# First node pass and attention merged into rounds, agg gathered onto r, Gram diagonals, x2 + h2 summed on VectorE

### What does this kernel compute?

```python
h = maximum(layernorm(x), 0)
score = sum(h[src] * h[dst], -1)                     # first layer: attention per dst
a = softmax of score over the edges of one dst
agg = segment_sum((h @ W_conv + b_conv)[src] * a[:, None], dst)
o = agg + relu(h @ W_res + b_res)                    # r = relu(...)
x2 = x + (o - mean(o)) * rsqrt(var(o) + eps) * gamma + beta   # mean and var over all nodes
h2 = maximum(layernorm(x2), 0)                       # second layer
m = gelu(gelu([h2[src], h2[dst], edge] @ W_m1 + b_m1) @ W_m2 + b_m2)
boxes = segment_sum(m, dst)
out = x2 + h2 + gelu(gelu([h2, boxes] @ W_c1 + b_c1) @ W_c2 + b_c2)
```

### Which lines change?

The loops of the first node pass and of attention become one loop of rounds on each engine: a round does a pair of node steps and a pair of edge groups that lag by three rounds, and three rounds have edges only. Both halves share one Newton chain for the inverse deviations, and the PSUM banks are divided anew (a node's transposed h and r share two banks; an edge group's transposed h and r share one). The products 2 agg r and agg squared are no longer formed on VectorE and ScalarE: TensorE multiplies agg by r and by itself, and the diagonals of the two products are summed at the end. GpSimd does all scatters of agg and then all gathers, which accumulate onto the `src` half of r, loaded beforehand; the result is stored back, and `edge_agg` and its later addition go. The sum of x2 and h2 in the second pass moves from GpSimd to VectorE.

```diff
+LEAD = 3
+EDGES_ONLY = (9, 16, 23)
+AS = 6
-PUTS_AHEAD = 36
...
+        ROUNDS = LEAD + PAIRS + 2
+        def agg_gathered(i):
+            return max(0, min(G, 3 * i - 29))
...   SyncE, second pass
+            def load_src_r(g0, g1):
+                for g in range(g0, g1):
...
+                    Y_st.done(sp, g - AS)
+                    sp.dma_start(rows(agg_ring[g % AS][0:p, :]), side(edge_r[g][0:p, :], 1)).then_inc(R_ld.of(g), 16)
             def stash_agg(g0, g1):
...
-                    sp.dma_start(edge_agg[g][0:p, :], agg_ring[g % RS][0:p, :]).then_inc(Y_st.of(g), 16)
+                    sp.dma_start(side(edge_r[g][0:p, :], 1), rows(agg_ring[g % AS][0:p, :])).then_inc(Y_st.of(g), 16)
...
-                due = min(G, max(stashed, a - 1 - G + PUTS_AHEAD))
+                due = min(G, stashed + AS)
+                load_src_r(loaded, due)
+                loaded = due
+                due = max(stashed, agg_gathered(i))
                 stash_agg(stashed, due)
...   GpSimd
+            def gather_add(to, table, idx, signal):
+                A.indirect_dma_start(to, None, table[:, :], bass.IndirectOffsetOnAxis(ap=idx, axis=0),
+                                     bounds_check=limit, compute_op=ALU.add).then_inc(signal, 16)
...
-            for n in range(PUTS_AHEAD):
+            for n in range(G):
                 put_agg(n)
-            for s in range(S):
-                add_h2(s)
-                n = PUTS_AHEAD + s
-                if is_group(n):
-                    put_agg(n)
-                if n == G:
-                    G_p.all_done(pool, G)
-                if is_group(n - G):
-                    gather_agg(n - G)
...
+            G_p.all_done(pool, G)
+            for g in range(G):
+                gather_agg(g)
             for g in range(G):
-                if is_group(g + 2):
-                    add_agg(g + 2)
                 add_x(g)
-                if is_group(g + ahead):
-                    gather_agg(g + ahead)
...   VectorE, the merged loop
+            for t_ in range(ROUNDS):
+                steps = node_pair(t_)
+                edges = edge_pair(t_)
+                for s, n in zip(steps, edges):
+                    if s is not None:
+                        center(s)
                     if is_group(n):
                         edge_center(n)
                     if is_group(n - 2):
                         edge_weight(n - 2)
...
+                    invert_round(t_, 0 if new_steps else 2 * R, 2 * R + ER * len(new_edges),
+                                 max(new_steps, default=-1), max(new_edges, default=-1))
+                for s, n in zip(steps, edges):
+                    if s is not None:
...
+                        relu_scale(h_, h_, dstat(3, s, p), A_h)
                     if is_group(n):
                         edge_score(n)
-                    if is_group(n - 4):
-                        edge_agg_r(n - 4)
                     if is_group(n - 2):
                         edge_scan(n - 2)
...   VectorE, second pass
+            def add_h2(s):
+                p = nodes_of(s)
+                here = xb[s % XB][0:p, :]
+                dve.wait_ge(B_h.sem, B_h.after(s))
+                V.tensor_tensor(here, here, xc[s % CS][0:p, :], ALU.add).then_inc(B_y.sem, 1)
...
                     relu_scale(t_, t_, dstat(3, s, p), B_h)
+                for s in pair:
+                    add_h2(s)
...   TensorE
-                T.matmul(bank_sum[:, EW:2 * EW], twos[0:p, :], ragg[n % 2][0:p, :], start=False, stop=False)
-                pe.wait_ge(E_asq.sem, E_asq.after(n))
-                T.matmul(bank_sum[:, EW:2 * EW], ones[0:p, :], aggsq[n % 2][0:p, :], start=False, stop=(n == G - 1))\
-                 .then_inc(E_stat.sem, 1)
+                for k in range(2):
+                    two = here[:, k * P:(k + 1) * P]
+                    T.matmul(bank_sum[:, EW:EW + P], two, r_dst[:, 2 * k:2 * k + 2, :], start=False, stop=False)
+                    ins = T.matmul(bank_sum[:, EW + P:EW + 2 * P], two, two, start=False,
+                                   stop=(n == G - 1 and k == 1))
+                ins.then_inc(E_stat.sem, 1)
```

More of the change, by code:

```diff
@@ L190, in program @@
         inv = [sb(f"inv{q}", [P, EJ]) for q in range(2)]
-        ragg = [sb(f"ragg{q}", [P, EW]) for q in range(2)]
-        aggsq = [sb(f"aggsq{q}", [P, EW]) for q in range(2)]
+        gram = sb("gram", [P, 2, P])
         same = [sb(f"same{q}", [P, EG]) for q in range(2)]
@@ L202, in program @@
         x_ring = [sb(f"x_ring{q}", [P, EC]) for q in range(2)] + [gout[0][:, 0:EC], gout[0][:, EC:2 * EC]]
-        agg_ring = [sb(f"agg_ring{q}", [P, EW]) for q in range(RS)]
+        agg_ring = [sb(f"agg_ring{q}", [P, EW]) for q in range(AS)]
         bncol = sb("bncol", [P, 2])
         bnz = sb("bnz", [P, 2, D])
-        bne = sb("bne", [P, 2, D])
+        bne = sb("bne", [P, D])
+        gram_sum = sb("gram_sum", [P, 1])
         bnw = heT[0][:, :].rearrange("p (i d) -> p i d", d=D)
@@ L236, in program @@
         A_ss = stage("squares_summed")
-        A_inv = stage("deviations_inverted", NEWTON + 1)
+        N_inv = stage("node_and_edge_deviations_inverted", NEWTON + 1)
         A_h = stage("h_ready")
@@ L264, in program @@
         E_relu = stage("edge_r_ready")
-        E_st = slots("edge_r_stored", 6)
+        E_st = slots("edge_r_moved", AS)
+        R_ld = Slots(E_st.sems, before=G)
         E_f = stage("agg_ready", 3)
-        E_ra = stage("agg_times_r")
-        E_asq = stage("agg_squared")
         E_stat = stage("edge_stats_added")
         G_p = slots("agg_scattered", 4, 16 * EJ)
-        G_a = slots("edge_agg_gathered", RS, 16 * EJ)
-        Y_st = Slots(X_st.sems, before=G)
+        G_a = slots("agg_gathered_onto_r", AS, 16 * EJ)
+        Y_st = slots("r_with_agg_stored", AS)
         B_x = Slots(A_x.sems, before=S)
@@ L293, in program @@
         C_ld = Slots(E_x.sems, before=G)
-        C_ga = slots("gathered_agg_added", 4)
         C_x = slots("edge_x_added", 4)
-        C_ea = slots("edge_attr_loaded", 4)
+        C_ea = Slots(X_st.sems, before=G)
         C_sm = slots("same_prev_loaded", MS)
@@ L346, in is_group, with node_pair, edge_pair, gathered_by @@
             return 0 <= g < G
+        ROUNDS = LEAD + PAIRS + 2
+        def node_pair(t_):
+            if t_ < 0 or t_ in EDGES_ONLY:
+                return [None, None]
+            i = t_ - sum(1 for e in EDGES_ONLY if e < t_)
+            return [s if is_step(s) else None for s in (2 * i, 2 * i + 1)]
+        def edge_pair(t_):
+            return 2 * (t_ - LEAD), 2 * (t_ - LEAD) + 1
+        def gathered_by(us):
+            return max(0, min(G, int((us - 10.0) / 10.6)))
+        def round_start(t_):
+            return 11.6 * min(t_, LEAD) + 24.6 * max(t_ - LEAD, 0)
+        def agg_gathered(i):
+            return max(0, min(G, 3 * i - 29))
         def blocks(a, p):
@@ L451, in zero_rows, with stash_to @@
                 sp.dma_start(dense_rows(agg_rows, s), zero[0:p, :]).then_inc(s_zero, 16)
[L453 to L459, removed]
-                stash_x(stashed, due)
[L461 to L467, removed]
+            stashed = 0
+            def stash_to(due):
+                stash_x(stashed, due)
+                return max(stashed, due)
+            for t_ in range(ROUNDS):
+                a, b = edge_pair(t_)
+                s0, s1 = node_pair(t_)
+                u0, u1 = node_pair(t_ - 1)
+                now = round_start(t_)
+                stashed = stash_to(gathered_by(now))
+                if t_ == 2:
+                    store_same()
+                if t_ == LEAD:
+                    sp.wait_ge(s_same, 32)
+                for n in (a, b):
+                    if is_group(n):
+                        load_next(n)
+                if u0 is not None:
+                    store_r(u0)
+                if is_group(a - 2):
+                    store_edge_r(a - 2)
+                if s0 is not None and is_step(s0 + XS):
+                    load_x(s0 + XS)
+                if u1 is not None:
+                    store_r(u1)
+                if is_group(b - 2):
+                    store_edge_r(b - 2)
+                if s1 is not None and is_step(s1 + XS):
+                    load_x(s1 + XS)
+                if t_ >= LEAD:
+                    stashed = stash_to(gathered_by(now + 9.0))
+                    for z in range(4 * (t_ - LEAD), 4 * (t_ - LEAD) + 4):
                         if is_step(z):
                             zero_rows(z)
+                for n in (a + 2, b + 2):
                     if is_group(n):
-                        load_next(n)
+                        stashed = stash_to(min(G, n + 1))
+                        load_edge_x(n)
+                if t_ >= LEAD:
+                    stashed = stash_to(gathered_by(now + 18.0))
             def load_rows(s):
@@ L499, in load_edges @@
                 C_as.done(sp, g - 6)
-                if g < 6:
-                    E_st.all_done(sp, G)
```

(233 more changed lines are left out.)

60 lines of the change are left out of this document (12 added, 48 removed).

### Where does the old version spend its time?

How to read it: one execution, slowest core, us unless ns; L and a number is a source line. 1 busy time by engine, 2 the same in 40 slices (tenths; PEclk the granted TensorE clock), 3 DMA queues, 4 the chain that set the end, 5 groups by cost and what they waited for, 6 DMA issues and landing times.

```text
span 1732.7 us, 21894 instructions
## 1 busy us (share of the span) xinstructions
PE 1380.1 (80%) x6325; PEld 930.2 (54%) x6325; DVE 1413.4 (82%) x2471; ACT 847.1 (49%) x1497; POOL 1369.2 (79%) x1136
## 2 busy tenths in 40 slices
PE   3556666488888888639999999998689879999993
PEld 2233333377777777527667666766444435545541
DVE  8799999679898888639999899987277768889872
ACT  4577777322223232226776677675133334443432
POOL 7777777777777777778888788878666888888776
PEclk9688888668788787668998899888588989999987
DMA  7577775677774432614546556555565656766620
GB/s 214 179 238 219 224 228 169 218 275 255 255 262 127 129 112 88 220 33 150 205 170 206 200 180 227 198 157 172 99 129 128 117 108 118 146 120 139 132 49 19
DMA packets 161365, 286.37 MB, mean 165 GB/s; under 512 B 59156, under 2 KB 70131, under 8 KB 161248
## 3 DMA queue, kind: packets, MB, share of 16 engines
q1 hardware_dynamic: 93136, 235.12, 39.9%
q0 software_dynamic: 68112, 49.85, 17.1%
HBM read 164.48 MB, written 121.80 MB: 165 GB/s over the span
## 4 chain that ended last, share of the span: by engine, by line
PE 28%; DVE 27%; POOL 22%; issue 14%; DMA 5%; ACT 3%; SPq 0%; POOLq 0%; DVEq 0%; ACTq 0%
POOL agg_rows L597 6%; POOL agg_ring L593 5%; POOL out L597 5%; DVE stat L758 5%; DVE stat L766 4%; PE banks L1510 3%; PE banks L1457 3%; POOL xt L642 3%; PE banks L1378 3%; DVE xc L768 2%; DVE sums L841 2%; PE banks L1533 2%; PE banks L1531 2%; PE banks L1361 2%; PE banks L1507 2%
## 5 line engine op out<-in xcount | busy, mean ns | idle before, releaser
L593 POOL DMA_INDIRECT agg_ring<-agg_rows,edge_idx x196 | 249.2, 1271 | 70.2 <-issue 53.4
L593 POOL DMA_INDIRECT x_ring<-in_x,edge_idx x200 | 235.4, 1177 | 63.3 <-issue 62.4
L597 POOL DMA_INDIRECT agg_rows<-agg,put_first x196 | 222.7, 1136 | 57.9 <-issue 54.8
L597 POOL DMA_INDIRECT out<-agg,put_last x196 | 214.9, 1096 | 59.6 <-issue 59.3
L593 POOL DMA_INDIRECT gout<-in_x,edge_idx x192 | 212.0, 1104 | 58.5 <-issue 57.3
L1457 PEld LDWEIGHTS banks<-packed,cT 97*128 97x128 f32 (+1 forms) x1568 | 203.6, 212 | 42.9 <-issue 41.0
L1457 PE MATMUL banks<-packed,cT 97*128 97x64 f32 (+1 forms) x1568 | 212.4, 298 | 0.3
L1331 PE MATMUL banks<-hT,packed 128*128 128x512 f32 (+1 forms) x196 | 124.5, 769 | 81.4 <-ACT hT L1085 81.4
L1322 PE MATMUL banks<-ident,xc 128*128 128x128 f32 (+1 forms) x784 | 127.0, 309 | 58.0 <-DVE xc L772 58.0
L1447 PE MATMUL banks<-hT,packed 64*96 64x512 f32 (+1 forms) x392 | 120.1, 689 | 62.9 <-ACT cT L1185 58.7
L1322 PEld LDWEIGHTS banks<-ident,xc 128*128 128x128 f32 (+1 forms) x784 | 107.2, 167 | 100.2 <-DVE xc L772 68.0
(11 more groups left out here) (156 smaller groups left out, 3186.3 us busy)
## 6 DMA issues: line engine op xcount, KB each, us to landing
xt<-in_x SPq DMA_DIRECT2D x84, 512.0 KB, 5.2
r_rows<-rT SPq DMA_DIRECT2D x48, 512.0 KB, 4.6
agg_rows<-rb SPq DMA_DIRECT2D x48, 512.0 KB
out<-xt SPq DMA_DIRECT2D x36, 512.0 KB, 3.0
part<-edge_x SPq DMA_DIRECT2D x48, 256.0 KB, 3.7
edge_r<-rr SPq DMA_DIRECT2D x48, 256.0 KB, 3.9
rT<-r_rows SPq DMA_DIRECT2D x24, 512.0 KB, 7.0
part<-r_rows SPq DMA_DIRECT2D x24, 512.0 KB, 7.4
```

The costliest lines, as they stand in the source:

```text
L593: A.indirect_dma_start(to, None, table[:, :], bass.IndirectOffsetOnAxis(ap=idx, axis=0), bounds_check=limit, oob_is_err=False).then_inc(si ...
L597: A.indirect_dma_start(table[:, :], bass.IndirectOffsetOnAxis(ap=idx, axis=0), rows_of, None, bounds_check=limit, oob_is_err=False).then_i ...
```

### How long did it take before?

| what | value |
|---|---|
| time, median of 3 runs | 1730.97 us (1727.88 to 1734.38) |
| profiled execution: its own time / its span | 1734.51 us / 1732.7 us |
| VectorE (DVE), TensorE (PE), GpSimd (POOL), ScalarE (ACT) busy | 1413.4, 1380.1, 1369.2, 847.1 us |
| last h of the first node pass (VectorE, line 772) | starts at 310.32 us |
| last gather of x for an edge (GpSimd, line 593) | starts at 569.89 us |
| last product of agg and r (VectorE, line 864) | starts at 714.44 us |
| first x2 of the second node pass (VectorE, line 940) | starts at 726.72 us |
| first sum of x2 and h2 (GpSimd, line 642) | starts at 770.95 us |
| last final row of the second node pass (VectorE, line 952) | starts at 1230.78 us |
| last row of the edge stage (VectorE, line 1027) | starts at 1706.56 us |

### Did it help?

Slower: a run takes 12.7% more time than it did.

The changed kernel takes 1947.26 us (median of 10 runs, 1942.76 to 1952.48) against 1731.46 us for the kernel before (10 runs): ratio 1.1267, 95% interval 1.1233 to 1.1301. It is 12.7% slower. Ratios are formed from the fast runs of each kernel, so they can differ a little from the quotient of two medians. The profiled execution took 1946.79 us, with a span of 1944.8 us.

The account below looks back on a forecast made before the run. VectorE was to bound the merged pass and the second pass, with TensorE over 90% in the edge stage. 1731 - 64 - 30 + 25 - 25 = 1637, put at 1640 us for the gathers onto r; 8 times in 10 between 1590 and 1705.

Parts of the forecast that it names:

- VectorE fills the merged pass: Merged node and attention pass: VectorE does about 575 us of work, 605 at 95%, ending near 650 instead of 714, gaining 64.
- The gathers of x end at 571 us as before: Merged pass: GpSimd's gathers of x end at 571 us, unchanged, and the last groups need some 70 us behind them.
- The stall of 30 us at the start of the second pass goes: Start of second node pass: moving the h2 sum off GpSimd removes VectorE's stall of about 30 us.
- VectorE pays 25 us net for the sums of x2 and h2: Second pass: 49 sums cost VectorE 60 us; about 35 return without GpSimd's sums beside them; net 25 lost.
- The gathers onto r may pace the second pass a little: Second pass: gathers onto r, now after all scatters, may slow it a little, moving the sum from 1637 to 1640 us.
- The edge stage gains 25 us: Edge stage: waits on agg rows shrink as GpSimd no longer gathers or adds agg there; 25 us with shorter scatter tail.
- The strongest way to a slower kernel: Accumulating gathers over 2 us, not 1.3, hold SyncE's queue and second pass some 100 us longer: 1745 us; slower 0.07.

### Why was the prediction wrong?

Forecast were 1640 us; measured were 1947.26 us against 1731.46. **The main cause is the order of SyncE's instructions in the merged loop.** In each round it first loads the masks of the segment scans into two buffers, which are free only when the scans at the end of VectorE's round are done; behind that wait, in the same queue, stand the loads of the rows with which VectorE begins its next round. The round becomes a chain: VectorE's work, some 9 us of issues, 9 us until the loaded rows can be used. Three rounds from 372.83 to 487.44 us took 38.2 us each, and the median round of the pass, from one pair of scans to the next, took 35.0 us; with the mask loads moved to the end of SyncE's round the median was 23.3 us, the merged pass ended 216 us earlier (679.8 against 896.1 us) and the kernel took 1731.84 us, 215 us less.

Point by point:

- *VectorE fills the merged pass, about 575 us of work at 95%, and it ends near 650 us.* This step failed. The amount of work was about right (VectorE's busy total fell from 1413.4 to 1379.7 us), but a count of busy time tells nothing of who issues the loads: VectorE was at 51 to 65% from 100 to 900 us. Even with the order mended the pass ends near 680 us, with VectorE at 77 to 93%: most rounds then take 23 us, which is two groups of gathers of x at GpSimd's 11.6 us each, and the chain of waits of that kernel stands on those gathers for 20% of the span. The gain over before is 36 to 38 us, not 64.
- *The gathers of x end at 571 us as before.* They ended near 731 us, since the ring into which they write is stored away by the same SyncE queue; with the mask loads last they end near 572 us.
- *The stall of 30 us at the start of the second pass goes, and VectorE pays 25 us net for the sums of x2 and h2.* The mechanism holds. VectorE had waited 26.6 us for GpSimd's first sum there, and this wait is gone. The sums cost 1217 ns each. The centring operation with two inputs from SBUF, 1662 ns on average while GpSimd's sums ran in the same pass, is back at 1231, and the final rows' sum went from 1459 to 1224. In the kernel before, the 20 centrings that overlapped a sum of GpSimd took 2.32 us on average, and the 26 that overlapped none, from 770 us on, took 1.23. The Trainium skill, "SBUF — State Buffer", section "Who interferes with whom", says that a VectorE instruction with two SBUF inputs contends with a GpSimd instruction that reads SBUF; this trace agrees, and the reductions with one input stayed at 1220 ns. With plain gathers and the mask loads last the second pass, from the statistics to its last final row, took 494.4 us against 513.2 before: 19 us gained, forecast 5.
- *The gathers onto r may pace the second pass a little (3 us in the sum).* The mechanism was named and its size missed; it is the second cause. Plain gathers of agg at their quickest took 0.99 to 1.01 us, accumulating ones 1.54, and their mean rose from 1271 to 1730 ns: here accumulation costs about half a microsecond an instruction. The Trainium skill, "DMA: Bandwidth & Descriptors", section "SWDGE vs HWDGE vs iDMA", says that accumulation during a transfer is to be had from GpSimd alone; no run here tried another engine. The cost is paid in two places. In the second pass SyncE stores away three groups of gathers for each pair of node steps and loads the rows of later steps behind that: VectorE waited 36.6 us for node rows, and its last eight pairs of steps took 21.6 to 25.1 us each, most of the earlier ones 18.5. In the edge stage the additions of x that open it stand behind all the gathers in GpSimd's order, and TensorE waited 66.3 us there. Leaving the accumulation out saved 60 us in the changed kernel, 38 of them in the second pass and 19 in the edge stage, and 67 us with the mask loads last (1664.38 against 1731.84). The kernels without accumulation leave the r of the source out of their result: they price the accumulation and are no replacement.
- *The edge stage gains 25 us.* From the last final row to the last edge row it took 487.7 us, against 475.8 before, with that wait of 66.3 us inside. Taking the wait off leaves about 421 us, an estimated gain of 54. (With plain gathers and the mask loads last it took 459.3 us with a wait of 37.9 inside: the same 421.) Before, GpSimd gathered agg until 1353.6 us and added it to the edges' r among the rest of the stage; now the gathers come ahead of the stage in one piece. The tail of scatters stayed at 26 to 27 us.
- *The strongest way to a slower kernel, 1745 us by gathers over 2 us that hold SyncE's queue and with it the second pass, 100 us longer.* It named the right queue, and a mechanism that cost 38 us of the second pass with gathers of 1.73 us on average: they held SyncE for 138.7 us there. But it was not the main wait: in the same queue the merged pass had lost 178.5 us by then.

With both causes taken out the kernel went from 1947 to 1664 us, 2 to 4% below the kernel before by the interval. That is 67 us saved of the 91 forecast, and in a kernel that leaves the r of the source out. Not shown is whether a form that keeps the accumulation can reach that: no run moved it or put the additions of x among the gathers.

### What carries over to other kernels?

When two loops are merged, read the queue that issues the loads as one more engine: for every wait in it, ask which loads stand behind it, and whether the wait is for the end of the round that those loads are to feed. A wait that protects a small buffer (here the masks) belongs behind the loads of the next round; another buffer may do as well, but was not tried here. And price an accumulating gather by the issuing engine's time and by what waits behind it in other queues, not by the transfers that it saves elsewhere.

### What did the runs show of the hardware?

The accumulating gather has a price of its own on GpSimd: 1.54 us at the median in the changed kernel, from 1130 to 1300 us, beside 1.01 us without accumulation in the kernel with plain gathers and the mask loads last, from 1110 to 1200 us. It is no matter of VectorE's traffic alone, since the median stayed at 1.54 us from 1432 to 1484 us, where VectorE was all but idle (busy for 11% from 1400 to 1500 us). The transfers differ too: GpSimd's queue moved the same 43.4 MB in 64,000 packets with accumulation and in 39,360 without it, which is nearly one packet more for each of the 25,000 gathered rows.

The last group of edges, which fills 106 partitions and not 128, costs more rather than less. The end of the gathers in the kernel with accumulation and the mask loads last (start, duration, engine, line, operation):

```profile
1257.76 1.54 POOL L636 DMA_INDIRECT agg_ring<-agg_rows,edge_idx  x1 [0.30 <-issue]
1259.61 2.77 POOL L636 DMA_INDIRECT agg_ring<-agg_rows,edge_idx  x1 [0.30 <-issue]
```

The same place in the kernel with plain gathers and the mask loads last:

```profile
1200.83 1.01 POOL L636 DMA_INDIRECT agg_ring<-agg_rows,edge_idx  x1 [0.30 <-issue]
1202.14 1.65 POOL L636 DMA_INDIRECT agg_ring<-agg_rows,edge_idx  x1 [0.30 <-issue]
```

In each pair the first line is the last gather of a full group and the second the first of the group of 106. The scatters of the final rows show the same: 1.55 to 1.59 us for the last four, of that group, and 0.97 for the two ahead of them. Why it is dearer, no run tells.

Who pays when VectorE and GpSimd meet is also to be seen in the kernel before, where GpSimd's sum of x2 and h2 took 2.35 to 2.52 us in most cases. In seven cases it began while VectorE's operation of line 772, with two inputs from SBUF as well, was under way: VectorE kept its 1.22 us, and the sum took 3.26 to 3.28. Where the sum began first, VectorE's centring took 2.04 to 2.86 us in place of 1.23. It is no strict rule: three times VectorE's operation (lines 768 and 952) began first and was drawn out even so, to 3.48 to 4.16 us.
